# A causal convolution of four taps, on VectorE or as shifted products added up in PSUM

**Profile.** One profiled execution on the slowest core, in us unless ns is written; L12 is line 12 of the kernel. 1 busy time (PEld: TensorE's weight loads), 2 busy tenths in 40 slices (PEclk: granted clock), 3 DMA queues, 4 the chain that ended last, 5 costly groups with the idle time before them and its releaser, 6 DMA issues. The chain is left out here.

```text
span 3709.0 us, 55340 instructions
## 1 busy us (share of the span) xinstructions
PE 2678.3 (72%) x20644; PEld 1581.0 (43%) x20644; DVE 2194.4 (59%) x4610; ACT 1400.4 (38%) x2411; POOL 573.6 (15%) x581
## 2 busy tenths in 40 slices
PE   4778769999957777996887889658887981433351
PEld 2445436666633333443444333335554550222241
DVE  4887834444467754544565555347775224999756
ACT  3545524555522222221332444217782331444321
POOL 1232320000000003332332000011114003000003
PEclk8888869999989997998898999878997995777765
DMA  2000000000000001000000000200001011000020
GB/s 75 2 1 2 1 6 4 7 4 6 1 0 1 0 25 34 2 2 7 10 10 2 1 0 0 76 15 9 10 5 50 20 37 40 1 1 1 1 68 23
DMA packets 40452, 51.69 MB, mean 14 GB/s; under 512 B 8843, under 2 KB 30420, under 8 KB 39060
## 3 DMA queue, kind: packets, MB, share of 16 engines
q1 hardware_dynamic: 38164, 44.19, 3.7%
q0 software_dynamic: 2048, 4.20, 0.4%
HBM read 39.19 MB, written 9.18 MB: 13 GB/s over the span
## 5 line engine op out<-in xcount | busy, mean ns | idle before, releaser
L135 POOL TENSOR_TENSOR l_rstd<-l_moments,w-1_minus_half 128x4 f32<-128x4 f32 x104 | 113.8, 1094 | 1713.1 <-DVE l_moments L129 1712.9
L1446 PE MATMUL l_p_out<-l_hidden,w_wd 128*128 128x512 f32 x400 | 217.6, 626 | 23.4 <-DVE l_hidden L1698 12.3
L1434 PE MATMUL l_p_gate<-l_h_t,w_wg 128*128 128x512 f32 x400 | 216.3, 624 | 7.4 <-DVE l_parts L112 7.4
L1211 DVE TENSOR_REDUCE l_top<-l_p_score 128x4 f32<-128x1024 f32 x64 | 78.3, 1224 | 223.3 <-PE l_p_score L997 223.3
L2888 DVE SCALAR_TENSOR_TENSOR l_mix<-l_decay,l_cb 128x1024 f32<-128x1024 f32 x128 | 163.8, 1289 | 62.5 <-ACT l_decay L2789 57.5
L814 DVE TENSOR_REDUCE l_top<-l_ring 128x8 f32<-128x1024 f32 x128 | 150.7, 1219 | 71.0 <-PE l_ring L630 70.6
L348 ACT ACTIVATE l_probs<-l_probs,l_minus_top 128x128 f32<-128x128 f32 x512 | 156.8, 393 | 53.3 <-DVE l_minus_top L418 53.2
L1698 DVE TENSOR_TENSOR l_hidden<-l_act_out,l_p_spread 128x512 f32<-128x512 f32 x128 | 87.9, 687 | 126.5 <-ACT l_act_out L1514 86.6
L2789 ACT ACTIVATE l_decay<-l_p_seg 128x1024 f32<-128x1024 f32 x128 | 129.7, 1021 | 79.5 <-PE l_p_seg L2643 78.1
L3163 PE MATMUL l_p_s<-w-1_ident,l_z 128*128 128x128 f32 x128 | 26.9, 399 | 178.0 <-ACT l_z L3202 178.0
L141 DVE TENSOR_SCALAR l_h<-x_res,l_moments,l_rstd 128x128 f32<-128x128 f32 (+1 forms) x384 | 113.6, 358 | 66.5 <-POOL l_rstd L135 66.5
(11 more groups left out here) (484 smaller groups left out, 6504.4 us busy)
## 6 DMA issues: line engine op xcount, KB each, us to landing
l_c_t<-in_ctx_t SPq DMA_DIRECT2D x24, 256.0 KB, 2.6
l_rows_in<-l_zero SPq DMA_DIRECT2D x1, 2432.0 KB
l_tile_h<-l_rows_in SPq DMA_DIRECT2D x38, 64.0 KB, 1.8
l_rows_out<-l_tile_y SPq DMA_DIRECT2D x38, 64.0 KB, 1.5
x_res<-in_x SPq DMA_DIRECT2D x1, 2048.0 KB, 7.5
w_mask<-in_mask SPq DMA_DIRECT2D x1, 2048.0 KB, 9.1
w_wg<-in_l2f_wg SPq DMA_DIRECT2D x1, 2048.0 KB
w_wu<-in_l2f_wu SPq DMA_DIRECT2D x1, 2048.0 KB
```

Source lines behind the costliest of these rows:

```text
L135: return nc.gpsimd.tensor_tensor(rstd[:, :], moments[:, :, 1], minus_half[:, 0:moments.shape[1]], ALU.pow)
L1434: out = nc.tensor.matmul(p_gate[s % 2][:, :], w["wg"][:, s, :], h_t[:, p, :], start=True, stop=True)
L1446: nc.tensor.matmul(p_out[:, :], w["wd"][:, s, :], hidden[:, s % 2, :], start=(s == 0), stop=(s == steps - 1 and kind != "top2")).then_inc( ...
```

**Starting point.**

| what | value |
|---|---|
| median of 3 runs | 3707.66 us (3707.55 to 3710.71) |
| profiled execution, its own time | 3710.76 us |
| its span in the profile | 3709.0 us |
| PE / DVE / ACT / POOL busy in the whole span | 2678.3 / 2194.4 / 1400.4 / 573.6 us |
| PE / DVE / ACT busy in the first 534 us, in which the state-space layer lies | 366.90 / 381.12 / 241.21 us |

**Task.**

```python
zxbcdt = jnp.einsum('bld,kd->blk', x, in_proj_w)      # x: (32, 128, 128)
z = zxbcdt[..., :256]
xBC = zxbcdt[..., 256:768]
dt_raw = zxbcdt[..., 768:]                            # 32 heads
K = conv_w.shape[1]                                   # 4 taps
xp = jnp.pad(xBC, ((0, 0), (K - 1, 0), (0, 0)))
conv = sum((xp[:, k:k + L, :] * conv_w[:, k] for k in range(K))) + conv_b
xBC = jax.nn.silu(conv)
x_ssm, Bm, Cm = xBC[..., :256], xBC[..., 256:384], xBC[..., 384:]
dt = 0.001 + (0.1 - 0.001) * jax.nn.sigmoid(dt_raw + dt_bias)
...
y = y * jax.nn.silu(z)                                # then RMS norm, output product, layer norm, residual
```

**Change tried.** Before, each block of 128 channels was projected by one product; ScalarE copied it into a tile with three zero columns ahead of each sequence and also wrote it, scaled by the last tap and with the bias added, to `conv`; VectorE then added the three other taps with three operations. After, the turned input `h_t` has the three zero columns ahead of each sequence, and the weights are scaled by each tap once, ahead of the groups (`conv_in_of`); each block is four products, with `h_t` shifted by k columns, added up in PSUM. ScalarE only adds the bias. The taps come in as a row broadcast to all partitions. The projections move from n = 3 and 4 to n = 3, 4, 5 and 6, the time steps from n = 5 to n = 6 (TensorE, VectorE) and from n = 7 to n = 8 (VectorE).

```diff
-        h_t = L.sbuf("h_t", [D, GROUP * T])
-        padded = L.sbuf("padded", [T, NC, GROUP, T + TAPS - 1])
+        h_t = L.sbuf("h_t", [D, GROUP, T + TAPS - 1])
+        conv_in_of = L.sbuf("conv_in_of", [D, TAPS, NC * T])
...
                 def project(j, c):
                     if c < 2:
                         pe.wait_ge(h_t_ready, j + 1)
                     else:
-                        pe.wait_ge(padded_ready, NC * j + c - 1)
-                    nc.tensor.matmul((p_b, p_a)[c % 2][:, :], w["conv_in"][:, c * T:(c + 1) * T], h_t[:, :],
-                                     start=True, stop=True).then_inc(conv_in, 1)
+                        pe.wait_ge(conv_biased, NC * j + c - 1)
+                    for k in range(TAPS):
+                        last = nc.tensor.matmul((p_b, p_a)[c % 2][:, :], conv_in_of[:, k, c * T:(c + 1) * T],
+                                                h_t[:, :, k:k + T], start=(k == 0), stop=(k == TAPS - 1))
+                    last.then_inc(conv_in, 1)
...
# body of TensorE
-                            if n == 3:
-                                project(j, 0)
-                                project(j, 1)
-                            if n == 4:
-                                project(j, 2)
-                                project(j, 3)
-                            if n == 5:
+                            if n in (3, 4, 5, 6):
+                                project(j, n - 3)
+                            if n == 6:
                                 time_steps(j)
...
# ScalarE
-                    nc.scalar.copy(h_t[:, :], p_a[:, :]).then_inc(h_t_ready, 1)
+                    nc.scalar.copy(h_t[:, :, TAPS - 1:], p_a[:, :].rearrange("p (u t) -> p u t", t=T)).then_inc(h_t_ready, 1)
...
-                    nc.scalar.copy(padded[:, c, :, TAPS - 1:], source)
-                    nc.scalar.activation(conv[:, q, c, :, :], source, ACT.Identity, bias=w["conv_b"][:, c:c + 1],
-                                         scale=w["conv_w"][:, c, TAPS - 1:TAPS]).then_inc(padded_ready, 1)
+                    nc.scalar.activation(conv[:, q, c, :, :], source, ACT.Identity, bias=w["conv_b"][:, c:c + 1])\
+                        .then_inc(conv_biased, 1)
...
# body of ScalarE
-                        if n in (4, 5):
-                            pad_block(j, q, 2 * (n - 4))
-                            pad_block(j, q, 2 * (n - 4) + 1)
+                        if n in (4, 5, 6, 7):
+                            bias_block(j, q, n - 4)
...
# VectorE, ahead of the groups
-                nc.vector.memset(padded[:, :, :, :].rearrange("p c u t -> p (c u t)"), 0.0)
+                nc.vector.memset(h_t[:, :, 0:TAPS - 1], 0.0)
+                nc.vector.tensor_tensor(conv_in_of[:, :, :], bcast(w["conv_in"][:, :], [D, TAPS, NC * T], 1),
+                                        w["conv_w"][:, :].rearrange("p (k c) -> p k c", k=TAPS), ALU.mult)
...
-                def tap(j, q, pair, k):
-                    if k == 0:
-                        dve.wait_ge(padded_ready, NC * j + 2 * pair + 2)
-                    for c in (2 * pair, 2 * pair + 1):
-                        last = nc.vector.scalar_tensor_tensor(conv[:, q, c, :, :], padded[:, c, :, k:k + T],
-                                                              w["conv_w"][:, c, k:k + 1], conv[:, q, c, :, :],
-                                                              ALU.mult, ALU.add)
...
# body of VectorE
-                        if n in (5, 6, 7):
-                            tap(j, q, 0, n - 5)
-                        if n == 5:
+                        if n == 6:
                             time_bias(j)
-                        if n == 7:
+                        if n == 8:
                             time_step(j, q)
-                        if n in (8, 9, 10):
-                            tap(j, q, 1, n - 8)
...
# loads
-    (0, "conv_w", "mam_conv_w", 0, False),
+    (0, "conv_w", "mam_conv_w", T, True),
```

More of the change, by code:

```diff
@@ L2526, in state_space @@
         conv_in = L.sem("conv_in")
-        padded_ready = L.sem("padded_ready")
-        convolved = L.sem("convolved")
+        conv_biased = L.sem("conv_biased")
         conv_ready = L.sem("conv_ready")
@@ L2582, in project @@
                     else:
-                        pe.wait_ge(padded_ready, NC * j + c - 1)
-                    nc.tensor.matmul((p_b, p_a)[c % 2][:, :], w["conv_in"][:, c * T:(c + 1) * T], h_t[:, :],
-                                     start=True, stop=True).then_inc(conv_in, 1)
+                        pe.wait_ge(conv_biased, NC * j + c - 1)
[3 more added lines that the diff above has]
+                    last.then_inc(conv_in, 1)
                 def time_steps(j):
-                    pe.wait_ge(padded_ready, NC * j + 3)
+                    pe.wait_ge(conv_biased, NC * j + 3)
                     for u in range(GROUP):
-                        last = nc.tensor.matmul(p_b[:, u * NH:(u + 1) * NH], h_t[:, u * T:(u + 1) * T], w["dt_in"][:, :],
+                        last = nc.tensor.matmul(p_b[:, u * NH:(u + 1) * NH], h_t[:, u, TAPS - 1:], w["dt_in"][:, :],
                                                 start=True, stop=True)
@@ L2608, in gates @@
                     else:
-                        pe.wait_ge(padded_ready, NC * j + 4)
-                    nc.tensor.matmul((p_a, p_b)[b][:, :], w["z_in"][:, b * T:(b + 1) * T], h_t[:, :], start=True, stop=True)\
+                        pe.wait_ge(conv_biased, NC * j + 4)
+                    nc.tensor.matmul((p_a, p_b)[b][:, :], w["z_in"][:, b * T:(b + 1) * T], h_t[:, :, TAPS - 1:],
+                                     start=True, stop=True)\
                         .then_inc(z_done, 1)
@@ L2712, in body @@
                             if not last_group:
-                                pe.wait_ge(padded_ready, NC * (j + 1))
+                                pe.wait_ge(conv_biased, NC * (j + 1))
                                 pe.wait_ge(dt_in, j + 1)
@@ L2742, in copy_h, with bias_block @@
                     act.wait_ge(trans, j + 1)
-                    nc.scalar.copy(h_t[:, :], p_a[:, :]).then_inc(h_t_ready, 1)
-                def pad_block(j, q, c):
+                    nc.scalar.copy(h_t[:, :, TAPS - 1:], p_a[:, :].rearrange("p (u t) -> p u t", t=T)).then_inc(h_t_ready, 1)
+                def bias_block(j, q, c):
                     act.wait_ge(conv_in, NC * j + c + 1)
                     source = (p_b, p_a)[c % 2][:, :].rearrange("p (u t) -> p u t", t=T)
-                    nc.scalar.copy(padded[:, c, :, TAPS - 1:], source)
-                    nc.scalar.activation(conv[:, q, c, :, :], source, ACT.Identity, bias=w["conv_b"][:, c:c + 1],
-                                         scale=w["conv_w"][:, c, TAPS - 1:TAPS]).then_inc(padded_ready, 1)
+                    nc.scalar.activation(conv[:, q, c, :, :], source, ACT.Identity, bias=w["conv_b"][:, c:c + 1])\
+                        .then_inc(conv_biased, 1)
                 def time_exp(j):
@@ L2761, in silus @@
                 def silus(j, q):
-                    act.wait_ge(convolved, 2 * j + 2)
+                    act.wait_ge(conv_biased, NC * (j + 1))
                     for c in (2, 3, 0, 1):
@@ L2776, in start @@
                     for c in range(NC):
-                        pad_block(0, 0, c)
+                        bias_block(0, 0, c)
                     time_exp(0)
@@ L2926, in start @@
                     norm_apply(0)
-                    for k in range(TAPS - 1):
-                        tap(0, 0, 0, k)
                     time_bias(0)
                     time_step(0, 0)
-                    for k in range(TAPS - 1):
-                        tap(0, 0, 1, k)
                     split(0, 0)
@@ L2973, in body @@
                             copy_x(j, 1)
-                pipelined(dve, order, start, body, per=2 + 4 + 2 + 4 + 3 + 2)
+                pipelined(dve, order, start, body, per=2 + 2 + 4 + 3 + 2)
                 gated(NG - 1, GROUP - 1, 1)
@@ L3761, in lay_out @@
     o["mam_z_in"], o["mam_conv_in"], o["mam_dt_in"] = c(w_in[:, :256]), c(w_in[:, 256:768]), c(w_in[:, 768:])
-    o["mam_conv_w"] = c(a["L0_attn_conv_w"].reshape(4, T, 4).transpose(1, 0, 2))
+    o["mam_conv_w"] = c(a["L0_attn_conv_w"].reshape(4 * T, 4).T).reshape(1, 16 * T)
     o["mam_conv_b"] = c(a["L0_attn_conv_b"].reshape(4, T).T)
```

**After the run.** New time over old: 1.0129, so slower.

The changed kernel takes 3754.68 us (median, 3751.79 to 3759.41) against 3707.61 us (3702.68 to 3710.71) before: ratio 1.0129, 95% interval 1.0112 to 1.0147, so 47 us slower. The profiled executions have spans of 3750.0 and 3709.0 us, 41.0 us apart.

What follows compares the result with a forecast made beforehand. No engine was taken as full; the limit passes from TensorE (projections) to VectorE (steps behind) and back. 3707.7 + 26 (+21 us in seven groups, +5 us first group, under 1 us setup) gave about 3733 us, range 3702 to 3758.

Steps and rivals of the forecast that it cites:

- The products add about 11 us a group: State-space stage, TensorE: twelve added float32 products a group, 0.96 us each, nearly all 11 us lengthening the period.
- The taps between the projections give little back: VectorE taps between a group's projections filled idle VectorE time, so removing them returns little; no separate size given.
- The later taps give back 6 to 7 us: Taps ahead of TensorE's 7.22 us wait: removing them returns 6 to 7 us in each group.
- the clock about 1 us: TensorE idles less and falls less often to the lower clock, returning about 1 us more a group.
- The net of a full period: Each of the seven groups that prepare a next one: about +3 us, +21 us together.
- The first group costs 5 us: Layer start, nothing to hide behind: products add 11 us, taps give back about 6, net +5 us.
- The scaling of the weights ahead of the groups: Before the groups, with the wider load of the taps, replaces a memset of similar length: under 1 us.
- The strongest way to the other side: 12.7 us TensorE idle a period absorbs the products: period about 52 us, kernel about 3700; chance of faster by over 0.2% 0.17.

**Why the prediction was right, and where a term was off.**

**The main cause.** The change put twelve more 128x512 float32 products a group on TensorE in a stretch in which TensorE already had next to no idle time, and took away VectorE work of which only a part was waited for. Leaving out three of the four products of each block in the changed kernel took it from 3754.68 to 3676.89 us, 78 us; doing the same with all steps at their old places took it from 3752.72 to 3675.59 us, 77 us. Leaving the taps out of the kernel before took it from 3708.7 to 3666.9 us, 42 us. Products that cost 77 to 78 us replaced taps worth 42 us. That is 36 of the 47 us of loss; the rest is 9 to 10 us that separates the two ways of having one product and no tap (3675.6 and 3666.9 us), which a profile of each puts down to TensorE's clock, for a reason that stays open, and a remainder inside the scatter of the runs.

**The time, 3733 us in a range of 3702 to 3758.** The measured 3754.68 us lies in the range, near its upper end, and on the side that was forecast. The loss was forecast as 25 us and came out as 47 us, so the direction and the range held and the size was missed by almost half. The forecast products were a little too dear and the forecast relief much too large; that the first error hid part of the second was luck.

**The products add about 11 us a group, nearly all on the path.** This held, a little smaller. A projection of four products takes 3.43 us at full clock until the next step's product begins (53.27 to 56.70 us in the trace of the changed kernel), 0.86 us a product and not 0.96, so twelve are 10.3 us; the stretch from a group's first projection to the output's sums (the sums of squares for the RMS norm of the group before) grew from 10.78 to 21.17 us in periods where no lower clock fell into it. At the start of the layer, where no unit runs beside them, they added 10.7 us. The "TensorE: Matmul & The Clock Gate" page of the Trainium skill, section "Wait — 56ns, not 53.3ns?", gives 215.7 ns between matmuls of 512 columns at full clock, and "FP8 and Floating Point Precision", section "TensorE Precision Notes", says that true float32 makes four passes: together 0.863 us as an estimate, and the trace agrees with 0.86.

**The taps between the projections give little back.** This held: the stretch from the first projection to the output's sums took 10.78 us with the taps and 10.78 us without any tap.

**The later taps give back 6 to 7 us, and the clock about 1 us.** This is the term that was mis-sized. Over four full periods, each from one group's first projection to the next group's, TensorE's idle time fell from 53.1 to 33.7 us, 4.9 us a period. The forecast took nearly all of the 7.22 us wait before the second gate product for the taps' doing. That product waits for the split parts: the running sums of the time steps, which ScalarE and VectorE split into bf16 parts before the PSUM tile that holds them may be written again. In the kernel before, TensorE stood from 269.42 to 276.64 us, and VectorE was busy for 7.07 us of that, but with taps for only 2.65 us (one pair, until 272.07). The rest was work that the change keeps:

```profile
271.99 1.42 DVE L2888 SCALAR_TENSOR_TENSOR l_mix<-l_decay,l_cb 128x1024 f32<-128x1024 f32 x1
273.34 0.59 DVE L2900 SCALAR_TENSOR_TENSOR l_y<-l_conv,w_d_skip,l_p_y 128x128 f32<-128x128 f32 x2
273.97 0.42 DVE L2903 TENSOR_TENSOR l_y<-l_y,l_gate 128x256 f32<-128x256 f32 x1
274.31 0.68 DVE L109 TENSOR_TENSOR l_rest<-l_p_b,l_high 96x512 f32<-96x512 f32 x1
275.02 0.42 DVE L110 CAST l_parts<-l_rest 32x512 bf16<-32x512 f32 x1
275.45 0.42 DVE L111 CAST l_middle<-l_rest 32x512 bf16<-32x512 f32 x1
275.91 0.68 DVE L112 TENSOR_TENSOR l_parts<-l_rest,l_middle 32x512 bf16<-32x512 f32 x1
```

The taps inside the four such waits come to 10.2 us (three times 2.65 and once 2.21), and with no tap at all the waits fell by 10.3 us, from 28.4 to 18.1 us. The changed kernel kept 19.0 us of waits in that chain: 9.9 us for the split parts and 9.0 us for the running sums' input. The other idle time of that stretch, some 10 us in four periods, did go with the taps. The clock's 1 us held: 48 products of 0.86 us are 41.2 us, and TensorE's busy time grew by 36.6 us, so by this estimate 1.1 us a period came back as the mean granted clock went from 0.84 to 0.92. So beside products of 10.3 us the change gave back 6.0 us a period. Without the added products, the changed kernel's period is 5.0 us shorter than that of the kernel before (57.6 to 52.5), while leaving out the taps alone made it 7.1 us shorter (57.6 to 50.5); the 2.1 us between the two are the part whose reason stays open. The net of a full period was +4.3 us (57.6 to 61.9) and not +3. The first two groups took 6.6 and 6.0 us more, the last one, together with the group behind it that prepares nothing, 3.7.

**The first group costs 5 us.** It cost more, 7.8 us up to the next group's first projection: its products added 10.7 us and its taps gave back 2.9 us, where I had expected 6. From the time steps' product to the second gate product the start took 12.2 us before and 9.3 us after (45.52 to 57.76 us and 56.70 to 65.98 us in the timelines). The first pair's taps had begun at 44.3 us, while the last projection and the time steps' product, up to 46.6 us, still ran; only what of them lay behind that was ever waited for. The scaling of the weights ahead of the groups, 2.27 us where a memset of 1.80 us stood, was small as forecast.

**The whole relief.** In the trace the layer ends 41.4 us later. By the growth of the stretches that hold them, the products account for some 85 us (74 in seven groups, 10.7 at the start), so the taps' removal gave back about 43 us, where the prediction had 56 in the groups and 6 at the start. The kernel with one product for each block gives the split in another way: its layer ends 78.1 us earlier than that of the changed kernel (460.57 and 538.71 us), which leaves 36.7 us of relief. Either way the relief fell short by 19 to 25 us, and the products were 3 to 10 us cheaper than the 88 forecast; the two make the 15 us between the forecast 26 and the 41.4 of the trace. The timed medians lie 6 us further apart, 47 us; the profiled execution of the changed kernel was its fastest (3751.79 us) and that of the kernel before (3710.76 us) took as long as its slowest timed run, so that much is scatter of the runs.

**The strongest way to the other side, that TensorE's idle time takes the products up.** It did not come. TensorE's idle time over four periods is 33.5 us with one product a block and 33.7 us with four. The idle time stands behind the output's sums, where TensorE waits for VectorE or ScalarE; the products stand in the stretch before, which had none in either kernel.

**What I took for a second cost, and was not.** After the change TensorE waits 1.6 to 2.3 us in every group for the running sums' input; before, it did so only at the start and, for 1.4 us, in the first group after it. Putting VectorE's time step back one place removed that wait from the groups and left the kernel at 3752.12 us, against 3754.68: over four periods the waits for the split parts grew from 9.9 to 19.9 us. Moving the steps alone in the kernel before brought the same wait and cost nothing that can be measured (ratio 1.0007, 0.9994 to 1.0021).

**What to carry to other kernels.**

Before work moves from one engine to another, price both sides by the stretch in which they stand: work added where an engine has no idle time costs its full busy time, here 37.3 us of span for 37.1 us of busy time over four groups, while work removed from the other engine is worth only what somebody waits for, here 42 us for 96 operations with some 80 us of busy time. The exchange itself was poor: one float32 product of 128x512 takes TensorE 0.86 us at full clock, and the VectorE operation that it replaces took 0.75 us in the median. Before a wait is booked as relief, look at what the releasing engine does inside it: of a wait of 7.22 us only 2.65 us were the work that was to go. And a new wait in the trace is no cost until the next wait behind it is looked at; put it back and see whether that one grows.

**What the runs showed of the hardware that was not expected.**

The same TensorE instructions cost different busy time by the clock that they met: in four periods 1984 instructions took 170.13 us at a mean granted clock of 0.91 (kernel before without taps) and 176.63 us at 0.87 (changed kernel, old places, one product). In the changed kernel the second gate product took 1.13 us after a wait of 1.53 us and 2.08 us after a wait of 3.09 us; the granted clock was 1.00 of full in the first and 0.50 in the second, the higher and the lower of its two levels (2.4 and 1.2 GHz):

```profile
366.96 2.08 PE L2611 MATMUL l_p_b<-l_h_t,w_z_in 128*128 128x512 f32 x2 [3.09 <-DVE l_parts L112]
```

```profile
429.35 1.13 PE L2611 MATMUL l_p_b<-l_h_t,w_z_in 128*128 128x512 f32 x2 [1.53 <-DVE l_parts L112]
```

The length of the wait alone does not tell the level: with one product for each block and every step at its old place, the same product took 1.57 us after a wait of 3.94 us, at a mean granted clock of 0.68, so partly at each level.

So a kernel with less work on TensorE can lose part of the gain to the lower clock: with one product in place of four the mean granted clock over the four periods fell from 0.92 to 0.89, and leaving out 48 products, 41.2 us at full clock by the 0.86 us of one, won 37.3 us.
